# Three transformer blocks on eight cores: new step lists for every engine, four context units in fp32, and norms turned by token half

### Which function is being tuned?

```
# layer 0: 16 heads of 16, both masks over 64 keys
x = x + attention(ln(x) @ w_qkv + b_qkv, mask_1x1xSxS2_fc1) @ w_ao + b_ao
x = x + attention(ln(x) @ w_q + b_q, ctx @ w_kv + b_kv, mask_Bx1xSxS2_ff1) @ w_co + b_co
x = x + gelu_tanh(ln(x) @ w1 + b1) @ w2 + b2                  # 256 -> 1024 -> 256
# attention: s = q k' / 4; s = s * mask - 10000 * (1 - mask); softmax(s) v

# layer 1, i = 1, 2: 16 heads of 128, keys = ctx and one bias key per head
q = ln(x) @ wq_i + bq_i                                       # 256 -> 2048
k = concat(ctx @ wk_i + bk_i, bias_k_i)                       # 64 + 1 keys
v = concat(ctx @ wv_i + bv_i, bias_v_i)
x = x + (softmax(q k' / sqrt(128)) v) @ wo_i + bo_i           # 2048 -> 256
# and at the end
x = x + gelu(ln(x) @ w_fc1 + b_fc1) @ w_fc2 + b_fc2
```

### What was edited?

All five lists are laid out anew. Beside that:

- The step `turn` is in two, one for each half of the tokens, and it writes to the two score banks instead of fill banks.
- The first product group behind a norm (`Q.0`, `Q.8`, `up.0.0`, `up.1.0`) does the products with the high part of both column blocks first (8 products), then those with the low part (4); before, each column block did 4 and 2.
- The mask of the self-attention comes with the constants (`small.1`) instead of a transfer of its own; `small.0` is second in the queue's list instead of fourth.
- `kv.1`, `kv.2` and `kv.3` are in `PLAIN` as `kv.0` is: no `hi` and no `lo` step, fp32 products from the stage buffer, which is free for the next load when the last of them is done.
- VectorE adds the row maximum in three blocks of scores instead of six; for the others ScalarE does it in eight `Exp` instructions instead of one.

```diff
-CONSTS = ("ident", "group", "parity")
-EARLY_SMALL = SMALL["ln1_s"][0]
+CONSTS = ("ident", "group", "parity", "self_mask")
+EARLY_SMALL = SMALL["self_mask"][0]
...
 "SP": """
-    x masks.1 load.self.k small.0 load.self.q load.self.vo bv_raw load.kv.0 c load.kv.1 bv_store rows.0 small.1 load.cross.kv bv_rel.0 load.kv.2
-    rows.1 bv_rel.1 load.kv.3 masks.2 load.kv.5 load.kv.4 bv_rel.2 load.cross.qo bv_rel.4 load.kv.6 load.kv.7 bv_rel.5 load.kv.8 bv_rel.3 load.w2.0.0
+    x small.0 load.self.k load.self.q load.self.vo small.1 bv_raw rows.0 c load.kv.0 bv_store load.kv.1 load.cross.kv load.kv.5 bv_rel.0
+    load.kv.2 rows.1 load.kv.4 load.cross.qo bv_rel.1 load.kv.3 load.kv.6 load.kv.7 masks.2 load.kv.8 bv_rel.2 load.w1.0.1 load.w1.0.0 bv_rel.5
...
 "PE": """
-    warm.13 turn.0 warm.7 Q0.1.0 K0.1.0 K0.1.1 Q0.1.1 S0.1.0 warm.2 S0.1.1 K.0 V0.1 V.0 T0.1.0 S0.1.2 O0.1.0 K.1 T0.1.1 S0.1.3 O0.1.1 T0.1.2 V.1
+    warm.13 turn.0.0 turn.0.1 warm.7 K0.1.0 Q0.1.0 K0.1.1 Q0.1.1 S0.1.0 warm.2 S0.1.1 K.0 V0.1 V.0 T0.1.0 S0.1.2 T0.1.1 O0.1.0 S0.1.3 K.1 T0.1.2
...
-SHIFTED_BY_DVE = {(SELF, 0), (SELF, 1), (SELF, 2), (SELF, 3), (CROSS, 1), (CROSS, 3)}
+SHIFTED_BY_DVE = {(SELF, 1), (CROSS, 1), (CROSS, 3)}
...
-PLAIN = {("kv", 0)}
+PLAIN = {('kv', 0), ('kv', 1), ('kv', 2), ('kv', 3)}
...
         def filled(f):
-            return fill_bank[FILL_BANK[f]]
+            return S[f[2]] if f[0] == "turn" else fill_bank[FILL_BANK[f]]
...
+            def columns_by_half(to, u, firsts, norm):
+
+                w, ready = unit(u), norm_ready(norm)
+                width = UNIT // KD if u[0] != "qo" else UNIT // 2 // KD
+                products = [(a, b, j, i) for b in range(2) for j in range(KD) for i in range(2) for a in range(2 - b)]
+                seen = set()
+                for n, (a, b, j, i) in enumerate(products):
+                    if (b, j) not in seen:
+                        pe.wait_ge(*ready(b, j))
+                        seen.add((b, j))
+                    last = pe.matmul(to[:, i * T:(i + 1) * T], w[a][:, j * width + firsts[i]:j * width + firsts[i] + P], hT[b][:, j, :],
+                                     start=(n == 0), stop=(n == len(products) - 1))
+                return last
...
                 elif kind == "turn":
-                    if key[0] == 0:
+                    n, t = key
+                    if n == 0 and t == 0:
                         pe.wait_ge(small_loaded, DMA)
+                    pe.wait_ge(z_done.sem, z_done.after((n, t)))
                     for p in range(KD):
-                        fill_free(st + (p,))
-                    for t in range(NT):
-                        pe.wait_ge(z_done.sem, z_done.after((key[0], t)))
-                        for p in range(KD):
-                            last = pe.transpose(filled(st + (p,))[:, t * P:(t + 1) * P], z[:, t, p * P:(p + 1) * P], const("ident"))
-                            if t == NT - 1:
-                                last.then_inc(full.sem, 1)
+                        last = pe.transpose(filled(("turn", n, p))[:, t * P:(t + 1) * P], z[:, t, p * P:(p + 1) * P], const("ident"))
+                        if t == NT - 1:
+                            last.then_inc(full.sem, 1)
```

More of the change, by code:

```diff
@@ L71 @@
     ("bq01", KD), ("bq02", KD), ("bk01", KD), ("bk02", KD),
-    ("ln1_s", KD), ("ln1_b", KD), ("ln2_s", KD), ("ln2_b", KD),
+    ("self_mask", SEQ), ("ln1_s", KD), ("ln1_b", KD), ("ln2_s", KD), ("ln2_b", KD),
     ("ln3_s", KD), ("ln3_b", KD), ("ln4_s", KD), ("ln4_b", KD), ("ln5_s", KD), ("ln5_b", KD),
@@ L92 @@
 "SP": """
-    x masks.1 load.self.k small.0 load.self.q load.self.vo bv_raw load.kv.0 c load.kv.1 bv_store rows.0 small.1 load.cross.kv bv_rel.0 load.kv.2
-    rows.1 bv_rel.1 load.kv.3 masks.2 load.kv.5 load.kv.4 bv_rel.2 load.cross.qo bv_rel.4 load.kv.6 load.kv.7 bv_rel.5 load.kv.8 bv_rel.3 load.w2.0.0
-    load.w1.0.0 load.w1.0.1 rows.2 load.w2.0.1 load.kv.9 load.qo.0 load.kv.10 load.qo.1 load.kv.11 load.qo.2 load.qo.5 load.qo.3 bv_rel.6 load.kv.12
-    load.qo.4 load.qo.6 load.qo.7 load.kv.13 load.kv.14 load.qo.8 load.qo.9 load.kv.15 load.qo.10 bv_rel.7 load.qo.12 load.qo.11 load.qo.13
@@ L97 @@
-    load.w1.1.0 load.w2.1.1 load.qo.15 load.qo.14 load.w1.1.1 load.w2.1.0 y.0 y.1
+    x small.0 load.self.k load.self.q load.self.vo small.1 bv_raw rows.0 c load.kv.0 bv_store load.kv.1 load.cross.kv load.kv.5 bv_rel.0
+    load.kv.2 rows.1 load.kv.4 load.cross.qo bv_rel.1 load.kv.3 load.kv.6 load.kv.7 masks.2 load.kv.8 bv_rel.2 load.w1.0.1 load.w1.0.0 bv_rel.5
+    load.w2.0.0 rows.2 bv_rel.4 load.w2.0.1 load.kv.9 bv_rel.3 load.kv.11 load.kv.10 load.qo.1 bv_rel.6 load.qo.0 load.qo.2 load.qo.4 bv_rel.7
@@ L98 @@
+    load.qo.3 load.qo.5 load.qo.7 load.qo.6 load.kv.12 load.kv.13 load.qo.9 load.qo.8 load.kv.14 load.qo.10 load.kv.15 load.qo.13 load.qo.11
+    load.qo.12 load.qo.14 load.qo.15 load.w1.1.0 load.w1.1.1 load.w2.1.1 load.w2.1.0 y.0 y.1
 """,
 "PE": """
-    warm.13 turn.0 warm.7 Q0.1.0 K0.1.0 K0.1.1 Q0.1.1 S0.1.0 warm.2 S0.1.1 K.0 V0.1 V.0 T0.1.0 S0.1.2 O0.1.0 K.1 T0.1.1 S0.1.3 O0.1.1 T0.1.2 V.1
-    ctx0.1.0 O0.1.2 T0.1.3 O0.1.3 K0.2.0 K0.2.1 V.2 ctx0.1.1 out0.1 K.2 K.3 turn.1 V.3 Q0.2.0 V0.2 S0.2.0 Q0.2.1 K.4 S0.2.1 V.4 K.5 T0.2.0 S0.2.2
@@ L102 @@
[L102 to L105, removed]
@@ L106 @@
-    V.14 S.9 T.8 Q.10 PV.8 S.10 T.9 Q.11 K.15 out.8.0 PV.9 out.8.1 T.10 S.11 Q.12 PV.10 out.9.0 out.9.1 T.11 S.12 Q.13 out.10.0 PV.11 out.10.1 T.12
-    S.13 Q.14 out.11.0 PV.12 out.11.1 S.14 T.13 Q.15 PV.13 out.12.1 S.15 T.14 out.12.0 out.13.0 PV.14 out.13.1 T.15 PV.15 out.14.0 out.14.1 out.15.0
-    out.15.1 warm.12 turn.5 warm.5 up.1.0 up.1.1 up.1.2 down.1.0.1 up.1.3 down.1.0.0 down.1.1.0 down.1.2.0 down.1.1.1 down.1.2.1 down.1.3.0 down.1.3.1
+    warm.13 turn.0.0 turn.0.1 warm.7 K0.1.0 Q0.1.0 K0.1.1 Q0.1.1 S0.1.0 warm.2 S0.1.1 K.0 V0.1 V.0 T0.1.0 S0.1.2 T0.1.1 O0.1.0 S0.1.3 K.1 T0.1.2
@@ new lines @@
+    O0.1.1 V.1 ctx0.1.0 O0.1.2 T0.1.3 K0.2.0 O0.1.3 K0.2.1 V.2 ctx0.1.1 out0.1 K.2 K.3 turn.1.0 turn.1.1 V.3 Q0.2.0 V0.2 Q0.2.1 S0.2.0 K.4 S0.2.1 V.4
+    T0.2.0 S0.2.2 T0.2.1 O0.2.0 S0.2.3 K.5 O0.2.1 T0.2.2 V.5 O0.2.2 ctx0.2.0 T0.2.3 K.6 O0.2.3 V.6 ctx0.2.1 V.7 out0.2 K.8 K.7 turn.2.0 turn.2.1 V.8
+    up.0.0 up.0.1 up.0.2 up.0.3 down.0.0.0 down.0.0.1 down.0.1.0 down.0.1.1 down.0.2.1 down.0.2.0 down.0.3.1 down.0.3.0 V.9 K.9 V.10 turn.3.0 turn.3.1
+    K.10 Q.0 Q.1 S.0 K.11 V.11 S.1 T.0 Q.2 PV.0 S.2 Q.3 T.1 out.0.1 PV.1 Q.4 S.3 T.2 out.0.0 out.1.0 PV.2 S.4 out.1.1 T.3 Q.5 out.2.0 PV.3 S.5 Q.6 T.4
@@ new lines @@
+    out.2.1 out.3.1 PV.4 S.6 out.3.0 T.5 Q.7 out.4.1 PV.5 S.7 T.6 out.4.0 K.12 PV.6 out.5.0 T.7 out.5.1 out.6.0 PV.7 V.12 out.6.1 out.7.1 out.7.0 K.13
+    V.13 turn.4.0 turn.4.1 K.14 Q.8 Q.9 S.8 V.14 S.9 V.15 T.8 Q.10 PV.8 T.9 S.10 K.15 Q.11 out.8.0 PV.9 T.10 S.11 out.8.1 Q.12 PV.10 out.9.0 out.9.1
+    T.11 S.12 Q.13 PV.11 out.10.0 out.10.1 S.13 T.12 Q.14 PV.12 out.11.0 out.11.1 T.13 S.14 Q.15 PV.13 out.12.1 T.14 S.15 out.12.0 PV.14 out.13.1
+    out.13.0 T.15 out.14.0 PV.15 out.14.1 out.15.0 out.15.1 warm.12 turn.5.0 turn.5.1 warm.5 up.1.0 up.1.1 up.1.2 up.1.3 down.1.0.1 down.1.1.0
@@ L109 @@
+    down.1.0.0 down.1.2.0 down.1.2.1 down.1.1.1 down.1.3.0 down.1.3.1
 """,
 "ACT": """
-    hi.self.k hi.self.q turn.0 Q0.1.0 Q0.1.1 hi.self.vo hi.c K.0 hi.kv.1 E0.1.0 T0.1.0 hi.cross.kv E0.1.1 hi.kv.2 T0.1.1 E0.1.2 K.1 T0.1.2 ctx0.1.0
-    E0.1.3 T0.1.3 hi.kv.3 ctx0.1.1 hi.kv.4 hi.kv.5 hi.cross.qo K.2 K.3 turn.1 hi.kv.6 Q0.2.0 Q0.2.1 K.4 E0.2.0 hi.kv.7 K.5 T0.2.0 E0.2.1 T0.2.1 E0.2.2
-    hi.kv.8 T0.2.2 E0.2.3 hi.w1.0.1 T0.2.3 hi.w1.0.0 ctx0.2.0 K.6 hi.w2.0.0 ctx0.2.1 K.7 K.8 turn.2 hi.kv.9 hi.w2.0.1 up.0.0 hi.kv.10 up.0.1 hi.qo.0
@@ L114 @@
[L114 to L117, removed]
@@ L118 @@
-    up.1.1 up.1.2 up.1.3
+    hi.self.k hi.self.q turn.0 hi.self.vo Q0.1.0 Q0.1.1 K.0 E0.1.0 E0.1.1 T0.1.0 hi.cross.kv hi.c T0.1.1 E0.1.2 T0.1.2 E0.1.3 ctx0.1.0 K.1 T0.1.3
+    hi.kv.5 ctx0.1.1 hi.kv.4 hi.cross.qo K.2 turn.1 K.3 hi.kv.6 Q0.2.0 Q0.2.1 hi.kv.7 K.4 E0.2.0 T0.2.0 E0.2.1 hi.kv.8 T0.2.1 E0.2.2 hi.w1.0.1 T0.2.2
+    E0.2.3 K.5 ctx0.2.0 T0.2.3 K.6 hi.w2.0.0 ctx0.2.1 hi.w1.0.0 hi.w2.0.1 hi.kv.9 K.8 turn.2 K.7 hi.kv.10 up.0.0 hi.kv.11 up.0.1 up.0.2 hi.qo.0 up.0.3
+    hi.qo.1 hi.qo.2 hi.qo.4 K.9 hi.qo.3 turn.3 K.10 Q.0 S.0 Q.1 K.11 T.0 S.1 Q.2 PV.0 hi.qo.5 S.2 T.1 Q.3 PV.1 hi.qo.7 Q.4 T.2 S.3 hi.qo.6 PV.2 T.3
@@ L119 @@
+    S.4 Q.5 PV.3 hi.kv.12 S.5 T.4 Q.6 PV.4 hi.kv.13 S.6 T.5 Q.7 PV.5 T.6 S.7 hi.qo.8 PV.6 T.7 hi.qo.9 PV.7 hi.kv.14 hi.kv.15 K.12 K.13 hi.qo.10 turn.4
+    hi.qo.11 K.14 Q.8 Q.9 S.8 S.9 T.8 Q.10 PV.8 hi.qo.12 S.10 K.15 T.9 Q.11 PV.9 hi.qo.13 T.10 S.11 Q.12 PV.10 hi.qo.14 T.11 hi.qo.15 S.12 Q.13 PV.11
+    hi.w1.1.0 T.12 S.13 Q.14 PV.12 hi.w2.1.0 T.13 S.14 Q.15 PV.13 hi.w2.1.1 T.14 S.15 PV.14 T.15 PV.15 hi.w1.1.1 turn.5 up.1.0 up.1.1 up.1.2 up.1.3
 """,
 "DVE": """
-    stats.0 z.0 lo.self.k set_up turn.0 K0.1.0 K0.1.1 S0.1.0 S0.1.1 E0.1.0 E0.1.1 V0.1 V.0 S0.1.2 O0.1.0 E0.1.2 S0.1.3 O0.1.1 E0.1.3 V.1 ctx0.1.0
@@ L122 @@
```

(72 more changed lines are left out.)

### Where does the old version spend its time?

One profiled execution on the slowest core, in us unless ns is written; L12 is line 12 of the kernel. 1 busy time (PEld: TensorE's weight loads), 2 busy tenths in 40 slices (PEclk: granted clock), 3 DMA queues, 4 the chain that ended last, 5 costly groups with the idle time before them and its releaser, 6 DMA issues.

```text
span 206.7 us, 5218 instructions; the slowest of 8 cores (203.5 to 206.7 us)
## 1 busy us (share of the span) xinstructions
PE 193.3 (94%) x2150; PEld 178.4 (86%) x2150; DVE 137.5 (67%) x309; ACT 126.5 (61%) x247; POOL 104.3 (50%) x63
## 2 busy tenths in 40 slices
PE   7599997999979799999999999999999999989894
PEld 7597796989869789998898899998989899879894
DVE  2359896878874888965856547449564746647781
ACT  2144774775778079637776876677547785751830
POOL 4044776396626826469026481486904449005820
PEclk9889999999999999999999999999999999999999
DMA  4988998811875282755501402994733220300001
GB/s 95 219 274 169 232 270 214 232 47 54 187 281 194 62 265 88 297 135 138 192 3 29 177 5 98 357 167 146 206 101 98 108 105 5 101 3 0 3 0 51
DMA packets 9815, 27.95 MB, mean 135 GB/s; under 512 B 1184, under 2 KB 2496, under 8 KB 9792
## 3 DMA queue, kind: packets, MB, share of 16 engines
q1 hardware_dynamic: 9792, 27.62, 45.9%
HBM read 27.09 MB, written 0.52 MB: 134 GB/s over the span
## 4 chain that ended last, share of the span: by engine, by line
PE 72%; DMA 9%; ACT 6%; DVE 4%; POOL 4%; issue 2%; SPq 1%; DVEq 0%; ACTq 0%
PE fill L243 41%; PE acc L243 15%; DMA stage<-in_w_units 6%; PE S L1038 5%; PE PT_C L1061 4%; DMA small_sb<-in_small 3%; POOL ring_lo L509 3%; PE S L1046 2%; ACT kT_early L607 2%; PE PT_C L916 1%; PE S L957 1%; ACT ring_hi L557 1%; PE PT_C L982 1%; PE PT_C L968 1%; DVE ring_lo L670 1%
## 5 line engine op out<-in xcount | busy, mean ns | idle before, releaser
L509 POOL TENSOR_TENSOR ring_lo<-stage,ring_hi 128x1024 fp32r<-128x1024 f32 (+1 forms) x38 | 91.7, 2428 | 64.5 <-ACT ring_hi L557 64.2
L557 ACT ACTIVATE ring_hi<-stage 128x1024 fp32r<-128x1024 f32 (+1 forms) x44 | 45.0, 1040 | 11.1 <-DMA stage<-in_w_units 10.3
L243 PE MATMUL fill<-hT_hi,ring_hi 128*128 128x256 f32 x108 | 31.9, 300 | 0.5 <-DVE hT_lo L694 0.5
L243 PE MATMUL fill<-hT_hi,ring_lo 128*128 128x256 f32 x108 | 30.0, 282 | 0.0
L243 PE MATMUL fill<-hT_lo,ring_hi 128*128 128x256 f32 x108 | 28.5, 283 | 0.0
L798 DVE SCALAR_TENSOR_TENSOR ctxT_lo<-PT_C,small_sb,ctxT_hi 128x256 fp32r<-128x256 f32 x32 | 14.0, 479 | 16.6 <-ACT ctxT_hi L622 16.6
L243 PEld LDWEIGHTS fill<-hT_hi,ring_hi 128*128 128x128 f32 x108 | 20.6, 191 | 1.6 <-DVE hT_lo L694 0.9
L243 PEld LDWEIGHTS fill<-hT_hi,ring_lo 128*128 128x128 f32 x108 | 20.6, 191 | 0.0
L607 ACT ACTIVATE kT_early<-fill,bk_rel 128x256 f32<-128x256 f32 x28 | 11.7, 471 | 14.4 <-PE fill L243 11.0
L243 PEld LDWEIGHTS fill<-hT_lo,ring_hi 128*128 128x128 f32 x108 | 19.8, 191 | 0.0
L516 POOL TENSOR_TENSOR rstd<-mv,power 128x1 f32<-128x1 f32 x12 | 6.6, 554 | 25.2 <-DVE mv L654 25.1
(11 more groups left out here) (126 smaller groups left out, 485.9 us busy)
## 6 DMA issues: line engine op xcount, KB each, us to landing
stage<-in_w_units SPq DMA_DIRECT2D x43, 512.0 KB, 5.5
bv_rel<-bv_scratch SPq DMA_DIRECT2D x8, 256.0 KB, 6.9
stage<-in_w_units SPq DMA_DIRECT2D x2, 256.0 KB, 6.4
rows_sb<-in_rows SPq DMA_DIRECT2D x1, 512.0 KB, 5.8
rows_sb<-in_rows SPq DMA_DIRECT2D x1, 384.0 KB, 9.5
x_sb<-in_x SPq DMA_DIRECT2D x1, 256.0 KB, 2.8
c_raw<-in_cT SPq DMA_DIRECT2D x1, 256.0 KB, 8.3
bv_scratch<-bv_raw SPq DMA_DIRECT2D x1, 256.0 KB, 3.1
```

The lines of the kernel that those rows point to most:

```text
L243: done = pe.matmul(out, weights(a, part), moving(b, part), start=(first and n == 0), stop=(last and n == len(products) - 1))
L509: pool.tensor_tensor(lo, whole, hi.bitcast(F32), ALU.subtract).then_inc(unit_lo[False].sem, 1)
L557: act.activation(hi, whole, ACT.Copy).then_inc(unit_hi.sem, 1)
```

### How long did it take before?

| what | us |
|---|---|
| median of 3 runs (209.71 to 211.19) | 210.25 |
| the profiled execution, its own time | 208.75 |
| its span on the slowest core, core 4 | 206.7 |
| spans of the eight cores | 203.5 to 206.7 |
| TensorE busy | 193.3 (94%) |
| TensorE weight loads (beside the products) | 178.4 (86%) |
| VectorE busy | 137.5 (67%) |
| ScalarE busy | 126.5 (61%) |
| GpSimd busy | 104.3 (50%) |

### What did the forecast say?

TensorE, busy for 94% of the span, was taken as the bound. The terms -1.5 - 0.5 - 1.3 + 1.5 = -1.8 us gave 208.4 us, 8 times in 10 between 205.2 and 211.4.

### Did it help?

New time over old: 0.985, so faster.

| | before | after |
|---|---|---|
| time, median of 4 runs, us | 210.34 (209.71 to 211.19) | 207.24 (206.61 to 207.58) |
| ratio to before, 95% interval | | 0.985 (0.9819 to 0.9882) |
| the profiled execution, its own time | 208.75 | 206.61 |
| its span on the slowest core | 206.7 | 204.6 |
| spans of the eight cores | 203.5 to 206.7 | 199.2 to 204.6 |

The kernel is 3.1 us (1.5%) faster. The page after, of core 0 (the slowest): the span, and the busy time of each engine.

A forecast was written before the change was run, and what follows sets the result against it.

The forecast's parts named there:

- The start: TensorE's first wait of 2.1 us, for constants: earlier constants gain 1.5 us, the first weight conversions bounding what comes next.
- The last norm: Wait for the low part in the last norm: eight high products instead of four cover it, gaining 0.5 us.
- New lists, even: The newly laid out lists, like shifting fewer score blocks on VectorE, were taken as neither gain nor cost.
- 50 to 70 us: TensorE idles 2.54 us there: three fewer units to split on GpSimd shorten the conversion chain, gaining half, 1.3 us.
- The fp32 products: Context key and value products, 0.46 us more each: 2.8 us for three units, counted as 1.5, part falling into waits.
- its way to the other side: Fp32 products cost TensorE fully, held stage buffers cancel GpSimd's saving: near 211.5 us; slower by over 1% given 0.18.

### Why the time was forecast nearly right, and for partly wrong reasons

**The main cause.** The kernel gained 3.1 us (210.34 to 207.24, ratio 0.985), and most of it behind the third norm. Profiled at full clock, the time from the turn of the third norm to the end fell from 132.76 to 129.42 us, 3.3 us. About half of that came from the hand-over from a norm to the next products: the turn in the score banks and the high products first, put on the old lists with nothing else, gave 132.76 - 131.03 = 1.7 us. ScalarE's last weight conversion moved ahead of the last turn gave 0.7 more (131.03 to 130.37), and with these alone the kernel took 207.0 us, ratio 0.985 (0.974 to 0.995), which is too wide to set it apart from the whole change. The rest of the new lists is worth 130.37 - 129.42 = 0.95 us there; which of their steps, or of the score blocks shifted on ScalarE instead of VectorE, was not tested. The three new fp32 units add nothing behind the third norm: with them split again it was 129.43.

Of the two norm parts the product order is worth 1.3 us in the new lists: with it alone undone, the time behind the third norm rose from 129.42 to 130.75 us. The turn in the score banks was never run alone, so its own share is not shown.

**The mechanism.** Before, a turn wrote to two of the three fill banks. Behind the fourth norm the next context product then waited 0.42 us until VectorE had read the third (`DVE v`, 0.70 us in the chain ahead of it). In the last norm the first product waited for the fill bank of the turn, until the column block in it had been split into its high and its low part. The chain of the kernel before, last norm:

```profile
190.02 0.59 PE fill L925 x4
...
190.64 0.51 DVE fill L689
...
191.20 0.56 DVE fill L689
...
191.79 0.43 DVE hT_lo L694
...
192.27 6.73 PE fill L243 x54
```

The first product starts 2.41 us behind the first transpose there. With the turn in the score banks it starts 1.6 us behind it, in the changed kernel (1.61), with the old product order (1.62) and on the old lists (1.62), so it was the bank that held it. But with the old order TensorE then waits inside the group, and the last stage took 16.57 us; only with the eight high products first did it take 16.04. The chain after, where TensorE goes from the transposes through its warm products straight to the group (L907):

```profile
188.73 0.58 PE S L938 x4
189.31 1.12 PE PT_C L931 x10
190.43 1.43 PE fill L907 x12
191.86 5.04 PE fill L244 x42
```

**The start: forecast 1.5 us, too much.** The first transpose comes 7.30 - 6.13 = 1.2 us earlier, but the first product of the normed tokens only about 0.7 us (median of the cores, 10.4 to 9.7 us). On four cores TensorE now waits 0.5 to 2.4 us for the low part of the first weights, and on three others 0.9 to 2.3 us for the first high part of the tokens; before, it waited at most 1.5 us for either. The forecast named a limit of this kind, the first weight conversions, and undersized it.

**The last norm: forecast 0.5 us from eight high products instead of four; the size was right, the reading of the row was not.** With the order alone put back, the last stage rose from 16.04 to 16.57 us. But the row of 0.5 us, a high product that waits for `hT_lo`, was no wait for data: that product does not read the low part. It was the fill bank, and the order alone could not have closed it. The stage gained 0.8 us, of which the order is 0.5.

**The other norms: not in the sum.** The forecast took only the last norm. The list of waits before had one of the others, which it passed over: of this row, 0.42 us is the first product behind the fourth norm, held by its bank.

```profile
PE fill L243 <- DVE v L774: 0.6, 2, 0.4
```

The stages of the first feed-forward and the first wide attention became 0.8 and 1.5 us shorter at full clock, the largest item of all. The norm parts on the old lists gave 0.4 and 0.75 us of it. "New lists, even" missed too: in those two stages they gave 0.4 and 0.8 us beyond the norm parts.

**50 to 70 us: forecast 1.3 us, because GpSimd would have three fewer units to split there; this step was wrong.** GpSimd splits those three units earlier, ahead of its part in the second norm. In the kernel before the last of them ends at 37.1 us, and the two conversions that stand in the chain between 53.56 and 58.2 us are of later units and had themselves waited for ScalarE (core 4, timeline of GpSimd):

```profile
34.69 2.41 POOL L509 TENSOR_TENSOR ring_lo<-stage,ring_hi 128x1024 fp32r<-128x1024 f32 x1 [1.78 <-ACT ring_hi L557]
53.56 4.67 POOL L509 TENSOR_TENSOR ring_lo<-stage,ring_hi 128x1024 fp32r<-128x1024 f32 x2 [3.46 <-ACT ring_hi L557]
```

With the three units in fp32 and the old lists, the stretch from the second to the third norm took 31.66 us, against 31.64 before. With the new lists it took 30.95 and 31.15 us, so what was gained there, 0.5 to 0.7 us, came with the lists. TensorE's idle time between 50 and 70 us went from 2.54 to 2.03 us on the slowest cores, and by the medians of the cores from 2.2 to 1.5 and 2.3 us in the two profiles after. GpSimd's two conversions have left the chain; one on VectorE (2.56 us) and the load of the values' bias rows (6.43 us) stand in their place, and TensorE waits 2.0 us for the add behind them.

**The fp32 products: forecast a cost of 1.5 us.** The 0.46 us of each set 1.89 us of the timeline, which runs to the end of the last product, against 1.43 us of the chain; in the chain an fp32 group takes 1.73 us, so 0.30 us more than a split one, and six make 1.8 us and not 2.8. On the old lists they cost 1.0 us from the first to the second norm (1.3 to 1.6 beside the two runs with the norm parts, whose lists are the same there), and the kernel took 210.3 us beside 209.7 for that of before (ratio 1.001, 0.997 to 1.005). In the new lists taking three back cost 3.2 us there (33.9 to 37.1, 209.2 us in all), with steps put in by hand. So on the old lists they gained nothing, and in the new ones at most 3.2 us; by how much stays open.

**The sum.** 208.4 was forecast and 207.24 measured, a gain of 1.8 against 3.1 us. Ahead of the third norm the items came to -1.5 - 1.3 + 1.5 = -1.3 us, and the medians of the cores give -1.0. That this agrees is partly luck, since each of the three items was off. From there on 0.5 us was put down, and it was 2.0 in the profile with the lower clock and 3.3 at full clock: this is the term that was most too small. Two smaller slips: the forecast called nearly all of the chain TensorE's, which has 72% of it, and its way to the other side, -1.5 - 0.5 + 2.8, adds up to about 211 us and not to 211.5.

### What carries over to other kernels?

When the first instruction behind a hand-over waits for something that it does not read, look for the buffer it writes. Here the bank of the hand-over held that product back by 0.8 us, and the freed time was worth most once the products behind it were put in an order that does not wait for the late part. After such a repair read the chain again: a 1 us conversion on ScalarE took nearly all of the gain in the last stage, and one step moved gave it back. Before you count a lighter engine as a gain, look up when the work that goes away is done. Read a change stage by stage, from one fixed instruction to the next: behind the third norm the stages here repeat to hundredths between cores, where the whole time moves by one per cent.

### What was not expected of the hardware?

In the first profile of the changed kernel the granted clock of all eight cores fell to 0.81 of 2.4 GHz for 11.7 to 15.2 us, in and after the first feed-forward, which is neither of TensorE's two levels; two cores had another such stretch of 6.3 us ahead of it. On core 0 TensorE had been busy for 9.37 us between 70 and 80 us, before it fell; in the second profile of the same kernel it was busy for 9.91 of them, and the clock stayed. 48 products took 6.41 us in that stretch against 5.75 in the kernel before, and the two stages lost (18.62 - 17.70) + (47.70 - 47.32) = 1.3 us. The runs beside the second profile took 206.79 us instead of 207.24, a difference within their spread. No other kernel profiled here showed the 0.81, with fp32 units or without, so the fp32 products alone do not bring it; what brings it on some occasions was not found. The Trainium skill, "TensorE: Matmul & The Clock Gate", Part 1, tells of a peak-current limiter that sets 13/16 of the clock for a whole die; 13/16 is the 0.81 of these records. It also says that the limiter holds while the load lasts; these records do not bear that out, as the clock came back to 1.00 with TensorE busy for 9.70 of the 10 us from 100 to 110 us.
